# Dividing the probabilities on GpSimd, and values as the stationary operand, in a pipelined local-attention decoder

### Which function is being tuned?

```python
for i in range(DEPTH):                       # 6 layers; x is (8, 256, 128)
    x = attn_layer(shift_tokens(x), Wqkv[i], q_scale[i], k_scale[i], Wo[i]) + x
    x = ffn_layer(shift_tokens(x), ln_g[i], ln_b[i], W1[i], b1[i], W2[i], b2[i]) + x

# in attn_layer: 16 heads of 64, windows of 32 tokens, keys of this window and the one before
q, k, v = split(x @ Wqkv, 3)                 # q, k: l2norm, learned scale, rotary
sim = jnp.einsum('bhwie,bhwje->bhwij', bq, bk2) * QK_SCALE
sim = jnp.where(mask, -jnp.finfo(sim.dtype).max, sim)
attn = jax.nn.softmax(sim, -1)
out = jnp.einsum('bhwij,bhwje->bhwie', attn, bv2)
return out.transpose(0, 2, 1, 3).reshape(b, n, INNER) @ Wo
```

### Which lines change?

The probabilities are multiplied by the inverse row sums on GpSimd (`normalise_p`, 128x1024 in place, twice per unit) before TensorE transposes them; `turn_p` waits for that. The values become the stationary operand (64x64) and the transposed probabilities the moving one (32 columns), so that the output comes out transposed, ready for the output projection. The four multiplications of the output on VectorE (`normalise`) and its sixteen 128x128 transposes per unit on TensorE (`turn_o`) are gone. To lay the two heads of a pair where both operands need them, the head order of the value weights, loaded by two DMAs in place of one, and the places in the probabilities are permuted (`slot_of`). In the order of work, GpSimd's additions and multiplications of the second tile are interleaved with the division, `keep_qk(a, q, 6)` goes ahead of `exp(a, 0)`, and `layer_out` ahead of `row_sum(a, 0)`.

```diff
@@ -158,7 +158,7 @@
 
     const = sem("consts_loaded")
     made = sem("consts_made")
-    wdma = [cnt(f"wqkv_chunk_loaded{c}", 16) for c in range(NCH)]
+    wdma = [cnt(f"wqkv_chunk_loaded{c}", 16 if c < 4 else 32) for c in range(NCH)]
     whi = cnt("wqkv_hi", NCH)
     wlo = cnt("wqkv_lo", NCH)
     odma = cnt("w_o_loaded", 16)
@@ -188,8 +188,7 @@
     p_turned = cnt("probs_transposed", 4)
     p_kept = cnt("probT_kept", 4)
     pv = cnt("pv_done", 4)
-    o_kept = cnt("out_normalised", 4)
-    o_turned = cnt("out_transposed", 4)
+    p_normed = cnt("probs_normalised", 2)
     oT_kept = cnt("outT_kept", 4)
     wo_done = cnt("wo_done", 1)
     x1_made = cnt("x1_made", 2)
@@ -214,7 +213,11 @@
     def pairs_view(t):
         return t.rearrange("p (h a d) -> p h a d", a=2, d=DH // 2)
 
-    ALL = (True, True, True)
+    def slot_of(v, z):
+
+
+        return v[:, :, 0::3, :] if z == 0 else v[:, :, 1:3, :]
+
 
     def units(body, layer_start):
 
@@ -246,8 +249,11 @@
                 if c < 4:
                     src = wq_d[l, :, c * CH:(c + 1) * CH]
                 else:
-                    src = wq_d[l, :, 2 * INNER:].rearrange("k (g a d) -> k a g d", a=2, d=DH)[:, c - 4, :, :]
-                    dst = dst.rearrange("k (g d) -> k g d", d=DH)
+                    src = slot_of(wq_d[l, :, 2 * INNER:].rearrange("k (j s d) -> k j s d", s=4, d=DH), c - 4)
+                    dst = dst.rearrange("k (j r d) -> k j r d", r=2, d=DH)
+                    sp.dma_start(dst[:, :, 0, :], src[:, :, 0, :]).then_inc(wdma[c].sem, 16)
+                    sp.dma_start(dst[:, :, 1, :], src[:, :, 1, :]).then_inc(wdma[c].sem, 16)
+                    return
                 sp.dma_start(dst, src).then_inc(wdma[c].sem, 16)
 
             def load_wo(l):
@@ -413,10 +419,18 @@
                 pool.wait_ge(ln_eps.sem, ln_eps.at(u, 1))
                 nc.gpsimd.tensor_tensor(rv[:, :, 0], mv[:, :, 1], lnh[:, :], ALU.pow).then_inc(ln_root.sem, 1)
 
+            def normalise_p(u, t):
+                pool.wait_ge(inved.sem, inved.at(u, t + 1))
+                v = prob[t][:, :, :, :].rearrange("p g a d -> p (g a) d")
+                r = rs[:, t, :, :].rearrange("p g a -> p (g a)").unsqueeze(2).broadcast_to([P, 2 * G, DH])
+                nc.gpsimd.tensor_tensor(v, v, r, ALU.mult).then_inc(p_normed.sem, 1)
+
             def body(i, j, p, on, new, ffn):
                 s1, s2, s3, s4 = on
                 if s2:
                     inv_norms(i - 1, 1)
+                if s3:
+                    normalise_p(i - 2, 1)
                 for f in range(4):
                     if s2:
                         norm(i - 1, 4 + f)
@@ -424,10 +438,17 @@
                         add(i, f)
                 if s1:
                     inv_norms(i, 0)
-                    for f in range(4):
-                        norm(i, f)
-                    for f in range(4, 8):
-                        add(i, f)
+                    norm(i, 0)
+                    norm(i, 1)
+                    add(i, 4)
+                if s2:
+                    normalise_p(i - 1, 0)
+                if s1:
+                    add(i, 5)
+                    norm(i, 2)
+                    add(i, 6)
+                    norm(i, 3)
+                    add(i, 7)
                 if s3:
                     ln_rstd(i - 2)
             units(body, tables)
@@ -442,7 +463,7 @@
                     split_chunk(l, c)
 
             def split_chunk(l, c):
-                act.wait_ge(wdma[c].sem, wdma[c].at(l, 16))
+                act.wait_ge(wdma[c].sem, wdma[c].at(l, wdma[c].per))
                 act.wait_ge(proj.sem, proj.at(l * B - 1, NCH + c + 1))
                 nc.scalar.activation(wh[:, c, :], wst[:, c % STAGE, :], ACT.Copy).then_inc(whi.sem, 1)
 
@@ -487,9 +508,9 @@
                                      ACT.Copy).then_inc(p_kept.sem, 1)
 
             def keep_oT(u, p, t, h):
-                act.wait_ge(o_turned.sem, o_turned.at(u, 2 * t + h + 1))
+                act.wait_ge(pv.sem, pv.at(u, 2 * t + h + 1))
                 act.wait_ge(wo_done.sem, wo_done.at(u - 1, 0))
-                nc.scalar.activation(oT[p][:, 4 * h:4 * h + 4, t * P:(t + 1) * P],
+                nc.scalar.activation(oT[p][:, h::2, t * P:(t + 1) * P],
                                      Bk[h][:, :].rearrange("p (g n) -> p g n", n=P), ACT.Copy).then_inc(oT_kept.sem, 1)
 
             def keep_xnT(u):
@@ -545,8 +566,8 @@
                 if s1:
                     square(i, 6)
                 if s2:
+                    keep_qk(a, q, 6)
                     exp(a, 0)
-                    keep_qk(a, q, 6)
                 if s1:
                     square(i, 7)
                     if turn is not None:
@@ -634,7 +655,7 @@
                                 mm.then_inc(scored.sem, 1)
 
             def turn_p(u, t, h):
-                pe.wait_ge(exped.sem, exped.at(u, t + 1))
+                pe.wait_ge(p_normed.sem, p_normed.at(u, t + 1))
                 if t == 0:
                     pe.wait_ge(oT_kept.sem, oT_kept.at(u - 1, 2 + h + 1))
                 else:
@@ -651,24 +672,19 @@
                     if t:
                         pe.wait_ge(v_spread[1].sem, v_spread[1].at(u, 16 * 14))
                     pe.sem_inc(passed, 1)
-                for g in range(4 * half, 4 * half + 4):
+                for j in range(2 * half, 2 * half + 2):
                     for w in range(QW):
-                        for a in range(2):
-                            row = 64 * a
-                            mm = nc.tensor.matmul(Bk[a][W * w:W * w + W, g * DH:(g + 1) * DH],
-                                                  pT[t][row:row + 64, g, W * w:W * w + W],
-                                                  vw[p][row:row + 64, QW * t + w, g * DH:(g + 1) * DH],
-                                                  start=True, stop=True, skip_group_check=True)
-                            if g == G - 1 and w == QW - 1:
-                                mm.then_inc(pv.sem, 1)
-
-            def turn_o(u, t, h):
-                pe.wait_ge(o_kept.sem, o_kept.at(u, 2 * t + 2))
-                pe.wait_ge(p_kept.sem, p_kept.at(u, 2 * t + h + 1))
-                for g in range(4):
-                    mm = nc.tensor.transpose(Bk[h][:, g * P:(g + 1) * P],
-                                             prob[t][:, 4 * h + g, :, :].rearrange("p a d -> p (a d)"), ident[:, :])
-                mm.then_inc(o_turned.sem, 1)
+                        for odd in range(2):
+                            for z in range(2):
+
+
+                                g, row, a = 2 * j + odd, 64 * z, z ^ odd
+                                mm = nc.tensor.matmul(Bk[odd][64 * a:64 * a + 64, j * P + W * w:j * P + W * w + W],
+                                                      vw[p][row:row + 64, QW * t + w, g * DH:(g + 1) * DH],
+                                                      pT[t][row:row + 64, g, W * w:W * w + W],
+                                                      start=True, stop=True, skip_group_check=True)
+                                if z and j == G // 2 - 1 and w == QW - 1:
+                                    mm.then_inc(pv.sem, 1)
 
             def out_proj(u, p, ffn):
                 if ffn is not None:
@@ -717,9 +733,6 @@
                     turn_qk(a, 3)
                 if s4:
                     hidden(c, 0)
-                if s3:
-                    turn_o(b, 0, 0)
-                    turn_o(b, 0, 1)
                 if s1:
                     project(i, 1, new)
                 if s2:
@@ -759,9 +772,6 @@
                     ffn_out(c)
                 if s2:
                     turn_qk(a, 7)
-                if s3:
-                    turn_o(b, 1, 0)
-                    turn_o(b, 1, 1)
                 if s1:
                     project(i, 8, new)
                 if s2:
@@ -838,25 +848,17 @@
             def take_max(u, t, a):
                 dve.wait_ge(maxed.sem, maxed.at(u, 2 * t + a + 1))
                 if a == 0:
-                    dve.wait_ge(o_turned.sem, o_turned.at(u - 1, 2 * t + 2))
-                src = A[a][:, :].rearrange("p (g d) -> p g d", d=DH)
-                nc.vector.tensor_tensor(prob[t][:, :, a, :], src, mx[:, t, a, :].unsqueeze(2).broadcast_to([P, G, DH]),
-                                        ALU.subtract).then_inc(shifted.sem, 1)
+                    dve.wait_ge(p_turned.sem, p_turned.at(u - 1, 2 * t + 2))
+                src = A[a][:, :].rearrange("p (j r d) -> p j r d", r=2, d=DH)
+                dst = slot_of(prob[t][:, :, :, :].rearrange("p (j r) a d -> p j (r a) d", r=2), a)
+                top = mx[:, t, a, :].rearrange("p (j r) -> p j r", r=2).unsqueeze(3).broadcast_to([P, G // 2, 2, DH])
+                nc.vector.tensor_tensor(dst, src, top, ALU.subtract).then_inc(shifted.sem, 1)
 
             def row_sum(u, t):
                 dve.wait_ge(exped.sem, exped.at(u, t + 1))
```

(27 more changed lines are left out.)

### What did one profiled run look like?

How to read it: one execution, slowest core, us unless ns; L and a number is a source line. 1 busy time by engine, 2 the same in 40 slices (tenths; PEclk the granted TensorE clock), 3 DMA queues, 4 the chain that set the end, 5 groups by cost and what they waited for, 6 DMA issues and landing times. The chain is left out here.

```text
span 2140.9 us, 80561 instructions
## 1 busy us (share of the span) xinstructions
PE 1843.8 (86%) x32778; PEld 1363.2 (64%) x32778; DVE 1673.1 (78%) x3371; ACT 1202.1 (56%) x2229; POOL 1305.4 (61%) x2356
## 2 busy tenths in 40 slices
PE   2256788568999999999999999999899999999986
PEld 1114455346777777777777767777677776777773
DVE  4346666468888888888888888888888889888863
ACT  1202544435666666666666666666666666666652
POOL 0000000178787878778787878778787877778750
PEclk9756988879999999999999999999999999999996
DMA  1000000023222232222322223322233222222210
GB/s 31 11 0 23 23 8 7 27 64 102 60 65 67 63 97 68 57 69 58 98 69 60 66 63 76 86 59 64 62 77 91 67 57 69 67 70 68 59 46 20
DMA packets 121210, 122.70 MB, mean 57 GB/s; under 512 B 54342, under 2 KB 70932, under 8 KB 120852
## 3 DMA queue, kind: packets, MB, share of 16 engines
q1 hardware_dynamic: 120852, 117.67, 22.1%
HBM read 22.14 MB, written 1.05 MB: 11 GB/s over the span
## 5 line engine op out<-in xcount | busy, mean ns | idle before, releaser
L378 POOL TENSOR_TENSOR rotated<-times_cos,times_sin 128x512 f32<-128x512 f32 x384 | 489.3, 1280 | 56.7 <-DVE times_sin L828 53.5
L386 POOL TENSOR_TENSOR rotated<-rotated,inv_norm 128x512 f32<-128x512 f32 x384 | 394.8, 1044 | 7.5
L825 DVE TENSOR_TENSOR times_cos<-bank,rotary_tables 128x512 f32<-128x512 f32 x384 | 258.2, 672 | 136.0 <-ACT squares L459 72.1
L459 ACT ACTIVATE squares<-bank 128x512 f32<-128x512 f32 x384 | 228.8, 596 | 175.8 <-PE bank L607 170.6
L605 PE MATMUL bank<-w_hi,xs_hi 128*128 128x512 f32 x576 | 287.1, 498 | 41.9 <-DVE xs_lo L814 21.3
L614 PE MATMUL bank<-ident,rotated 128*128 128x128 f32 x1536 | 244.5, 282 | 48.3 <-ACT kT L477 43.6
L828 DVE TENSOR_TENSOR times_sin<-bank,rotary_tables 128x512 f32<-128x512 f32 x384 | 260.5, 678 | 0.0
L830 DVE TENSOR_REDUCE sum_squares<-squares 128x8 f32<-128x512 f32 x384 | 259.1, 675 | 0.0
L344 POOL MEMSET three_halves<- 128x32 f32 x1 | 0.1, 124 | 415.3 <-POOLq L1289 415.3
L614 PEld LDWEIGHTS bank<-ident,rotated 128*128 128x128 f32 x1536 | 171.0, 142 | 124.9 <-issue 94.4
L477 ACT ACTIVATE qT<-bank 128x512 f32<-128x512 f32 x192 | 114.8, 598 | 224.4 <-PE bank L614 224.4
(11 more groups left out here) (235 smaller groups left out, 3772.8 us busy)
## 6 DMA issues: line engine op xcount, KB each, us to landing
v_windows<-v_tokens SPq DMA_DIRECT2D x1440, 64.0 KB
w_stage<-in_Wqkv_dram SPq DMA_DIRECT2D x36, 256.0 KB, 3.6
w_o<-in_Wo_dram SPq DMA_DIRECT2D x6, 512.0 KB, 3.8
ctx_tok<-in_ctx_dram SPq DMA_DIRECT2D x8, 256.0 KB, 2.7
w<-in_W_dram SPq DMA_DIRECT2D x6, 341.0 KB
x_tok<-in_x_dram SPq DMA_DIRECT2D x8, 128.0 KB, 2.6
mask_rows<-in_mask_dram SPq DMA_DIRECT2D x8, 128.0 KB, 3.0
out_dram<-y_tok SPq DMA_DIRECT2D x8, 128.0 KB, 1.8
```

The lines of the kernel that those rows point to most:

```text
L378: nc.gpsimd.tensor_tensor(U[:, f // 4, f % 4, :], tc[:, f % 2, :], ts[:, f % 2, :], ALU.add).then_inc(added.sem, 1)
L386: nc.gpsimd.tensor_tensor(v, v, r, ALU.mult).then_inc(scaled.sem, 1)
L825: nc.vector.tensor_tensor(tc[:, f % 2, :].rearrange("p (h d) -> p h d", d=DH), Dk[k % 2][:, :].rearrange("p (h d) -> p h d", d=DH), cos, A ...
```

### How fast was the old version?

| | before |
|---|---|
| measured time | 2143.53 us (2140.79 to 2146.93) |
| profiled execution | 2142.71 us, its span 2140.9 us |
| TensorE matmul, busy | 1843.8 us, 86% |
| VectorE (DVE), busy | 1673.1 us, 78% |
| GpSimd (POOL), busy | 1305.4 us, 61% |
| ScalarE (ACT), busy | 1202.1 us, 56% |
| v_windows copies by DMA | 1440 of 64.0 KB |

### Did it help?

Slower: a run takes 7.8% more time than it did.

The changed kernel takes 2310.55 us (median of four runs, 2305.58 to 2314.14), against 2142.16 us for the kernel before beside it: a ratio of 1.0781, interval 1.0752 to 1.0810, 168 us slower. The prediction was 2190 us.

The account below looks back on a forecast made before the run. GpSimd was to bound the kernel: 29.9 us of old work plus 4.0 us of divisions, with about 1.1 us of waits and a few tenths, 34.9 to 35.3 us per unit; 48 us more, 2190 us, range 2135 to 2230 us.

Parts of the forecast that it names:

- The direction, slower: Whole kernel: slower by over 0.3%, chance 0.71; 1.0 us more per unit, 48 us in all.
- the price of the division: GpSimd: same form as the multiplications, 1.01 us for 512 columns, so 2 x 2.02 = 4.0 us added per unit.
- GpSimd becomes the bound: GpSimd in each unit: 29.9 us of work plus 4.0 us of divisions make 33.9 us, the whole present pace.
- the one on waits: GpSimd's first division waits for the inverse row sums, about 1.1 us per unit, with a few tenths more likely at the statistics.
- The savings: Per unit, VectorE loses four 0.64 us operations, 2.6 us; TensorE loses sixteen transposes, 2.1 us, alone worth up to 100 us.
- The strongest way to the other side: GpSimd's additions fall from 1.28 to 1.04 us: 1.9 us per unit back, pace 33.1 us, kernel 2100 us; faster overall: 0.17.

### Why the prediction named the right side and under a third of the size

The change makes the kernel 7.8% slower, 2142 to 2311 us. The main cause is that GpSimd's division, 1.9 us each time, stands between VectorE's row sums and TensorE's transposes, and that TensorE, which works through a fixed list, stops for it: 137 us of idle time in front of these transposes, where there were 0.3 us before. Of the 3.44 us by which a unit grew (33.96 to 37.40 us), this wait has the size of 2.85 us. With the division cut to 16 of its 1024 columns and all else kept, the wait was 6.7 us and the kernel took 2146.40 us (one run), the time of before.

**The direction, slower, was right**, and so was the price of the division: forecast 2.02 us from the 128x512 multiplication, measured 1.90 us. But the reason given for the direction, that GpSimd would be full, did not hold, so the right side was in part luck. The forecast was 48 us more, 168 us were measured.

**"GpSimd becomes the bound" was wrong.** The forecast counted 29.9 us of old work and 4.0 us of new on GpSimd, the whole of a unit's 33.96 us, and let that set the pace. Two kernels refute it. In the changed kernel GpSimd still waits 4.96 us per unit, as it did before (4.95 us), so its work with the division is 37.40 - 4.96 = 32.4 us. And the kernel before, with the same 1.9 us multiplications on GpSimd in the same places but on data that nobody waits for, took 2154.93 us, 12 us more than without them. The room was there; the forecast's 33.9 us of work were 1.5 us too high.

**The step that failed is the one on waits.** The forecast let the work fill the unit and put on top one wait of GpSimd for the inverse row sums, 1.1 us per unit, and "a few tenths" for the layer norm's statistics. (33.9 + 1.1 us and a few tenths are 35.0 to 35.3 us; the 48 us of the forecast, 1.0 us per unit, took the low end.) Measured were 1.85 us per unit for the row sums (89.0 us in total) and 2.95 us for the statistics (141.6 us). A wait of TensorE for the division, 2.85 us per unit, does not appear in the forecast: it did not ask what stands behind the division in TensorE's list. There the transposes of one unit's probabilities stand directly ahead of the output projection of the unit before, whose result VectorE and then GpSimd need for the statistics. So the wait comes round: GpSimd divides late, TensorE's projection is late, VectorE waits for it (90.8 us where it was 32.2 us), and GpSimd still waits 141.6 us for the statistics. With only the first tile's transposes moved behind the projection, the kernel took 2225.06 us: 85 of the 168 us hang on this one place in the list. The same move in the kernel before changed nothing (2141.32 us).

**The rest is the second tile's division, on two paths.** TensorE waits for it directly. And GpSimd's additions stand behind it in GpSimd's list: VectorE waits for them (187.1 us in the change, 63.7 us before), and TensorE's projections wait for VectorE's rotary products (64.5 us, 17.1 us before). When, besides the moved transposes, the second tile's division was put 2.3 us later, behind one addition, so that GpSimd hardly waited for the row sums, the time fell by 26 us to 2199.23 us: TensorE's wait for the rotary products fell from 66.1 to 32.2 us, and its wait for the divisions rose from 60.5 to 88.0 us. How the last 57 us, 2199 against 2142, divide over TensorE's remaining waits is not shown by a run.

**The loss needs both, a slow instruction and a handover.** GpSimd's time alone costs 12 us. The handovers with a division of 0.22 us (16 columns), in a kernel that also has the change's savings, cost nothing net. The whole loss comes with a slow instruction inside a handover that another engine's fixed list stops for.

**The savings were mostly as forecast and bought nothing.** The sixteen transposes (2.1 us per unit on TensorE) and VectorE's four multiplications are gone. But the values product grew from 166.2 to 219.7 us of busy time, 1.1 us per unit, although it moves half as many columns: a block of 64 of its instructions took 1.14 us against 0.86 us before. Its stationary operand is 64x64 and no longer 64x32, and loading it takes 135 ns against 106 ns. The forecast called this layout cheaper; it is dearer. The Trainium skill, "TensorEngine Tiling (Array Packing)", Tiling Modes, has four tiles of 64x64 in the array and eight of 64x32, with different tiles able to load and multiply in parallel; the longer block, 1.14 against 0.86 us, agrees with fewer of them side by side, but no run separates that from the longer loads. Even where the division took 0.22 us, the kernel with all these savings took the time of before.

**TensorE's clock is a small part.** In some units it was granted at half, 1.2 GHz, for some 3 us after the wait for the division, and the output projection took 4.99 us in place of 3.62. Over the run its instructions average 398 ns against 379 ns before, so 768 x 19 ns = 15 us of the 168 in the projection. Over all its instructions TensorE was busy for 1855.9 us, and for 1829.8 us when the same instructions ran with the division cut to 16 columns: those 26 us are an estimate of what the lower clock cost in all. The Trainium skill, "TensorE: Matmul & The Clock Gate", Part 1, says that idling brings the half rate and activity releases it; the granted clock of such a stretch, 1.00, then 0.50, then 0.96, agrees.

**The strongest way to the other side did not come.** The additions were to fall from 1.28 to 1.04 us once VectorE was less busy. VectorE was busy 94 us less, and they take 1.275 us.

**One result stays open in part.** With VectorE dividing right behind its row sums the kernel took 2357.15 us, slower still, although TensorE waited only 42.8 us for the division. It waited 96.9 us for rotary products and 49.9 us for the hidden values of the feed-forward part instead, so that its idle time stayed about that of the change, and for the same instructions it was busy 1913.7 us in place of 1855.9 us, at a lower granted clock. These 58 us cover the 47 us over the change. No run separates the waits, or shows why the clock fell more often.

### What carries over to other kernels?

Before an operation is moved to an engine with room, follow its result to the engine that consumes it and read what stands behind the consumer in that engine's list: a wait there is paid by work that has nothing to do with it. Room on an engine can be real and still be of no use to an operation in the middle of a handover; spare work on data that nobody needs measures the room, and the same operation cut to a few columns measures what its duration inside the handover costs. Put independent work that others wait for, here the output projection, ahead of an instruction that must wait.

### What did the runs show of the hardware?

- Halving the moving columns of a 64-row product (64 to 32) and doubling its stationary columns (32 to 64) made a block of it longer, 0.86 to 1.14 us.
- TensorE's granted clock fell to half between 1348 and 1349 us after a microsecond (1347 to 1348 us) in which it did nothing, itself preceded by several shorter pauses. It came back within some 3 us. With VectorE dividing, the mean granted clock from 1000 to 1400 us was 0.94, in the change 0.98, in the kernel before 1.00.
